# Second layer norm of a decoder layer folded into the feed-forward's down-projection, whose input is transposed raw during the previous phase

### Which function is being tuned?

```
def _layernorm(x, axis=-1, eps=1e-05):
    m = jnp.mean(x, axis=axis, keepdims=True)
    v = jnp.var(x, axis=axis, keepdims=True)
    return (x - m) / jnp.sqrt(v + eps)
...
def _L0_ffn_ref(x, router_w, A, B):
    flat = x.reshape(-1, D)
    logits = flat @ router_w.T
    topk_vals, topk_idx = jax.lax.top_k(logits, TOP_K)
    ...
    gates = jax.nn.softmax(sparse, axis=-1)
    mid = jnp.einsum('tf,erf->ter', flat, A)
    all_deltas = jnp.einsum('ter,eor->teo', mid, B) * LORA_SCALE
    delta = jnp.einsum('te,teo->to', gates, all_deltas)
...
x = _layernorm(x + _L0_attn_ref(x, ...), axis=-1)
x = _layernorm(x + _L0_xattn_ref(x, ctx_4096, ctx_4096, ...), axis=-1)
x = _layernorm(x + _L0_ffn_ref(x, L0_ffn_router_w, L0_ffn_A, L0_ffn_B), axis=-1)
```

### What does the change do?

`x2` is no longer normalised before it is transposed. The transposes of the raw `x2` and their splits go into `linear` of the same element (the last of eight into `heads` of the next), the split parts are held in `ct_part` in place of `t_part`, and the down-projection runs at the end of `linear` and between the key products of head 0. The norm is applied afterwards: the projected 68 columns are scaled by `rstd` and corrected by the mean times the row sums of `ar` (made once), and `x2` itself is scaled as the feed-forward's result is added; its mean part is left out, since the third norm takes a constant of a row away again.

```diff
@@ -38,7 +38,7 @@
             "q": n % 3, "qt": 3 + n % 2, "y": 5 + 2 * (n % 2), "yt": 6,
-            "x2t": (6, 7, 4)[n % 3], "mid": 5, "midt": 3, "gated": 2, "delta": (6, 7, 5, 4)[n % 4]}[stage]
+            "x2t": 6, "rowa": 3, "mid": 5, "midt": 3, "gated": 2, "delta": (6, 7, 5, 4)[n % 4]}[stage]
 
@@ -46,18 +46,18 @@
 
-    ffn_a = [("x2t", j, 0) for j in range(8)] + [("mid", 0, 0)] if ffn else []
-    midt = [("midt", 0, 0)] if ffn else []
+    mid = [("mid", 0, 0)] if ffn else []
+    midt = [("midt", 0, 0)] if ffn else [("rowa", 0, 0)]
     ffn_b = [("gated", 0, 0)] if ffn else []
     ffn_c = [("delta", k, 0) for k in range(8)] if ffn else []
     if not rest:
-        return ffn_a + midt + ffn_b + ffn_c
+        return mid + midt + ffn_b + ffn_c
     deltas = [ffn_c[:CH], ffn_c[CH:]]
 
     def turned(s, *cs):
         return [("et", s, c) for c in cs]
 
-    out = [("qk", 0, 0)] + heads("k", 0, 4) + heads("av", 0, 2) + ffn_a + turned(0, 0, 1) + [("qk", 1, 0)]
+    out = mid + [("qk", 0, 0)] + heads("k", 0, 4) + heads("av", 0, 2) + turned(0, 0, 1) + [("qk", 1, 0)]
     out += midt + [("g", 0, 0)] + turned(0, 2, 3) + ffn_b + heads("k", 1, 4) + heads("mt", 0, 3) + deltas[0]
@@ -65,7 +65,7 @@
         out += [("q", s, 0), ("qt", s, 0)]
-    return out + [(s, p, 0) for p in range(NT_ // 2) for s in ("y", "yt")]
+    return out + [(s, p, 0) for p in range(NT_ // 2) for s in ("y", "yt", "x2t")]
 
...
@@ -437,8 +440,7 @@
             def x2_turned(i, j):
-                pe.wait_ge(ln_done[1], (i - 1) * CH + j // 2 + 1)
-                pe.wait_ge(x2_normed, (i - 1) * CH + j // 2 + 1)
+                pe.wait_ge(*freed(i, "yt", j))
                 free(i, "x2t", j)
@@ -447,19 +449,24 @@
 
-            def x2_down(i):
-
-                for j in range(8):
-                    if j < 6:
-                        x2_turned(i, j + 2)
-                    pe.wait_ge(*freed(i, "x2t", j))
+            def x2_down(i, js):
+
+                for j in js:
+                    pe.wait_ge(*freed(i - 1, "x2t", j))
                     if j == 0:
                         free(i, "mid")
                     for dt in range(2):
                         last = three(bank("mid")[0:ARW, 0:T], lambda p: ar[:, 2 * j + dt, p, :],
-                                     lambda p: t_part[:, j % 2, p, dt * T:(dt + 1) * T],
+                                     lambda p: ct_part[:, 2 * j + dt, p, :],
                                      j == 0 and dt == 0, j == 7 and dt == 1)
                     last.then_inc(mid_used if j < 7 else bank_full[bank_of("mid", 0)], 1)
+
+            def a_sums():
+
+                pe.wait_ge(a_summed, 1)
+                free(0, "rowa")
+                mm(bank("rowa")[:, 0:ARW], cx[:], row_sums[:], start=True,
+                   stop=True).then_inc(bank_full[bank_of("rowa", 0)], 1)
 
@@ -498,14 +505,27 @@
 
+            def y_turned(i, q):
+                pe.wait_ge(*freed(i, "y", q))
+                free(i, "yt", q)
+                for k in range(CT_):
+                    for a in range(2):
+                        o = k * T + a * P
+                        last = nc.tensor.transpose(bank("yt", q)[:, o:o + P],
+                                                   ybuf[:, (2 * q + a) % 4, k * P:(k + 1) * P], ident[:])
+                last.then_inc(bank_full[bank_of("yt", q)], 1)
+
             def linear(i, nxt):
-                for s in range(3, NT_ + 7):
+                for s in range(3, NT_ + 4):
                     if s == 3:
                         mt(i, 3, 0)
                     if s < NT_:
                         q_product(i, s)
                     if s == 3:
                         mt(i, 3, 1)
+                    q, a = divmod(s - 9, 2)
+                    if 0 <= q < 5:
+                        (x2_turned if a else y_turned)(i, q)
                     n = s - 3
@@ -532,18 +552,14 @@
                         last.then_inc(y_made if a == 0 else bank_full[bank_of("y", pair)], 1)
-                    q, a = divmod(s - 8, 2)
-                    if a == 0 and 0 <= q < NT_ // 2:
-                        if q == NT_ // 2 - 1 and nxt is not None:
-                            qk(nxt, 0)
-                        pe.wait_ge(*freed(i, "y", q))
-                        free(i, "yt", q)
-                        for k in range(CT_):
-                            for a in range(2):
-                                o = k * T + a * P
-                                last = nc.tensor.transpose(bank("yt", q)[:, o:o + P],
-                                                           ybuf[:, (2 * q + a) % 4, k * P:(k + 1) * P], ident[:])
-                        last.then_inc(bank_full[bank_of("yt", q)], 1)
+                y_turned(i, 5)
+                if nxt is not None:
+                    qk(nxt, 0)
+                x2_turned(i, 5)
+                y_turned(i, 6)
+                x2_down(i + 1, range(0, 4))
+                x2_turned(i, 6)
+                y_turned(i, 7)
 
@@ -557,12 +573,9 @@
                     pe.wait_ge(wk_ready, 1)
-                kproj(i, 0)
+                kproj(i, 0, [(1, lambda: (x2_turned(i - 1, 7), x2_down(i, range(4, 6)))),
+                             (3, lambda: x2_down(i, range(6, 8)))] if ffn else [])
                 av(i, 0)
-                if ffn:
-                    x2_turned(i, 0)
-                    x2_turned(i, 1)
-                    x2_down(i)
                 turned_first(0)
@@ -571,7 +584,7 @@
                 if not ffn:
-                    pe.wait_ge(late_loaded, 16 * 7)
+                    a_sums()
                 kproj(i, 1, with_delta(0, range(0, 4)))
...
@@ -661,14 +673,18 @@
                 act.wait_ge(*raw_arrived(i, "ct", c))
+                if not (isinstance(i, int) and i == 0):
+                    if c < 3:
+                        act.wait_ge(mid_used, (i - 1) * 7 + 2 * c + 2)
+                    else:
+                        act.wait_ge(*full(i, "mid"))
                 activation(ct_part[:, 4 * c:4 * c + 4, HI, :], raw_slot("ct", c).rearrange("p (k n) -> p k n", k=4),
                            ACT.Copy).then_inc(ct_hi, 1)
 
             def x2t_hi_parts(i, j):
                 act.wait_ge(*full(i, "x2t", j))
-                if j >= 2:
-                    act.wait_ge(mid_used, (i - 1) * 7 + j - 1)
-                activation(t_part[:, j % 2, HI, :], bank("x2t", j)[:, :], ACT.Copy).then_inc(x2t_hi, 1)
+                activation(ct_part[:, 2 * j:2 * j + 2, HI, :], bank("x2t", j)[:, :].rearrange("p (k n) -> p k n", k=2),
+                           ACT.Copy).then_inc(x2t_hi, 1)
 
@@ -720,11 +736,6 @@
 
-            def md_copy(i):
-                act.wait_ge(*full(i, "midt"))
-                activation(md[:], bank("midt")[:, 0:T].rearrange("p (t n) -> p t n", t=CT_)[:, :, 0:ARW],
-                           ACT.Copy).then_inc(bank_free[bank_of("midt", 0)], 1)
-
             def gates_exp(i):
@@ -739,14 +750,6 @@
                            ACT.Copy).then_inc(x1_hi, 1)
-
-            def x2_norm(i, c):
-
-                if c == 0:
-                    act.wait_ge(ln_nmr[1], i)
-                cols = slice(c * 512, (c + 1) * 512)
-                activation(x2[:, 1, cols], x2[:, 1, cols], ACT.Identity, bias=nmr[:, 1, 1:2],
-                           scale=rstd[:, 1, 1:2]).then_inc(x2_normed, 1)
 
@@ -770,6 +773,9 @@
                 for s in range(3, NT_ + 5):
+                    q, a = divmod(s - 10, 2)
+                    if a == 0 and 0 <= q < 6:
+                        x2t_hi_parts(i, q)
                     n = s - 3
@@ -803,35 +809,22 @@
                     tanh(nxt, 0)
+                x2t_hi_parts(i, 6)
+                if nxt is not None:
                     xt_split_hi(nxt, 1)
 
             def heads(i, ffn):
                 ct_split_hi(i, 0)
-                if ffn:
-                    x2_norm(i, 0)
-                    x2_norm(i, 1)
-                    x2t_hi_parts(i, 0)
-                    x2t_hi_parts(i, 1)
-                    x2_norm(i, 2)
-                    x2_norm(i, 3)
-                    x2t_hi_parts(i, 2)
-                    x2t_hi_parts(i, 3)
                 ct_split_hi(i, 1)
                 if ffn:
-                    x2t_hi_parts(i, 4)
-                    x2t_hi_parts(i, 5)
-                    x2t_hi_parts(i, 6)
-                exp_keys(i, 0, [0])
-                if ffn:
-                    x2t_hi_parts(i, 7)
-                exp_keys(i, 0, [1, 2, 3])
+                    x2t_hi_parts(i - 1, 7)
+                exp_keys(i, 0)
                 if ffn:
                     mid_copies(i)
                 et_hi_parts(i, 0, 0)
                 et_hi_parts(i, 0, 1)
                 ct_split_hi(i, 2)
                 if ffn:
-                    md_copy(i)
                     gates_exp(i)
...
@@ -1121,6 +1111,8 @@
                 dve.wait_ge(late_loaded, 16 * 7)
+                v.tensor_reduce(row_sums[:], ar_staged.rearrange("p (n e) -> p e n", n=NT_), AX.X,
```

(103 more changed lines are left out.)

### What does the profiler show before the change?

The page is one execution under the profiler, slowest core; times in us unless marked ns, Lnnn a source line. Parts: engine busy times, 40 slices in busy tenths (PEclk is TensorE's granted clock), DMA queues, the critical chain, the costliest instruction groups (busy, mean ns, idle before and its releaser), DMA issues.

```text
span 2830.5 us, 53621 instructions
## 1 busy us (share of the span) xinstructions
PE 2480.9 (88%) x16002; PEld 2200.2 (78%) x16002; DVE 2368.7 (84%) x4828; ACT 1598.4 (56%) x5058; POOL 1435.1 (51%) x1120
## 2 busy tenths in 40 slices
PE   3898989989898998989989898998988989889895
PEld 3787778788787887778877787887878877878785
DVE  6779888898888978889798888878889788887975
ACT  2384663747557475563746647475574745638463
POOL 5264453645546364464645536355464644636441
PEclk8899999999999999999999999999999999999997
DMA  5011121112212021121211212022120211211100
GB/s 188 17 57 49 53 97 46 68 38 76 75 46 82 29 84 61 53 83 49 70 47 53 97 46 76 30 76 75 46 87 34 76 60 53 90 46 62 52 31 30
DMA packets 51348, 175.99 MB, mean 62 GB/s; under 512 B 5024, under 2 KB 5152, under 8 KB 46752
## 3 DMA queue, kind: packets, MB, share of 16 engines
q1 hardware_dynamic: 51104, 172.70, 17.4%
HBM read 139.13 MB, written 33.55 MB: 61 GB/s over the span
## 4 chain that ended last, share of the span: by engine, by line
PE 30%; DVE 23%; issue 20%; POOL 17%; ACT 8%; DMA 1%; POOLq 1%; DVEq 0%; ACTq 0%; SPq 0%
PE bank L344 7%; PE bank L346 7%; PE bank L345 7%; POOL e_buf L998 5%; POOL c_part L956 4%; DVE xa L1246 2%; POOL yr L1019 2%; PE bank L488 2%; DVE t_part L1196 2%; DVE xd_part L1146 2%; PE bank L446 2%; DVE xd_part L1152 2%; PE bank L397 2%; POOL xn_part L982 2%; ACT e_buf L682 2%
## 5 line engine op out<-in xcount | busy, mean ns | idle before, releaser
L760 ACT ACTIVATE e_buf<-bank,qmin 128x64 f32<-128x64 f32 x1024 | 311.7, 333 | 165.5 <-DVE e_buf L1323 165.5
L344 PE MATMUL bank<-ct_part,t_part 128*128 128x256 f32 x1024 | 316.3, 309 | 84.9 <-DVE t_part L1196 84.9
L344 PE MATMUL bank<-m_part,t_part 128*128 128x256 f32 x1024 | 313.3, 306 | 48.8 <-DVE t_part L1370 48.1
L998 POOL TENSOR_TENSOR e_buf<-e_buf,qrden 128x512 f32<-128x512 f32 x256 | 269.7, 1057 | 103.7 <-DVE qrden L1338 97.7
L346 PE MATMUL bank<-ct_part,t_part 128*128 128x256 f32 x1024 | 297.7, 291 | 0.0
L345 PE MATMUL bank<-ct_part,t_part 128*128 128x256 f32 x1024 | 297.0, 290 | 0.0
L346 PE MATMUL bank<-m_part,t_part 128*128 128x256 f32 x1024 | 289.0, 282 | 0.0
L345 PE MATMUL bank<-m_part,t_part 128*128 128x256 f32 x1024 | 288.7, 282 | 0.0
L693 ACT ACTIVATE t_part<-bank 128x512 fp32r<-128x512 f32 x256 | 149.9, 599 | 238.6 <-PE bank L346 224.7
L344 PEld LDWEIGHTS bank<-ct_part,t_part 128*128 128x128 f32 x1024 | 202.6, 198 | 95.3 <-DVE t_part L1196 72.5
L943 POOL TENSOR_TENSOR xt_part<-raw,xt_part 128x512 fp32r<-128x512 f32 x128 | 169.3, 1327 | 190.7 <-DVE xd_part L1152 129.6
(11 more groups left out here) (165 smaller groups left out, 8594.4 us busy)
## 6 DMA issues: line engine op xcount, KB each, us to landing
raw<-in_xt SPq DMA_DIRECT2D x64, 512.0 KB, 3.5
raw<-in_ctx SPq DMA_DIRECT2D x64, 512.0 KB, 4.6
xa<-in_x SPq DMA_DIRECT2D x64, 512.0 KB, 3.7
raw<-in_ctxt SPq DMA_DIRECT2D x64, 512.0 KB, 3.3
out<-x SPq DMA_DIRECT2D x32, 1024.0 KB, 3.8
vb<-in_bv_v SPq DMA_DIRECT2D x1, 1024.0 KB, 7.9
x<-in_bt SPq DMA_DIRECT2D x1, 1024.0 KB, 8.7
x<-in_art SPq DMA_DIRECT2D x1, 544.0 KB, 7.8
```

Source lines behind the costliest of these rows:

```text
L344: mm(dst, stat(HI), mov(HI), start=first, stop=False)
L760: one = activation(e_buf[:, o + h * LD:o + (h + 1) * LD], bank("q", s)[:, h * LD:(h + 1) * LD], ACT.Exp, bias=qmin[:, s % 2, h:h + 1], sca ...
L998: tt(v, v, qrden[:, n % 2, :].unsqueeze(2).to_broadcast([P, LH, LD]), ALU.mult).then_inc(q_norm, 1)
```

### What were the times without the change?

| | |
|---|---|
| time, median of 3 runs | 2838.09 us (2831.87 to 2845.87) |
| span of the profiled execution | 2830.5 us |
| TensorE matmul busy | 2480.9 us, 88% |
| VectorE busy | 2368.7 us, 84% |
| ScalarE busy | 1598.4 us, 56% |
| GpSimd busy | 1435.1 us, 51% |
| chain that ended last | PE 30%, DVE 23%, issue 20%, POOL 17%, ACT 8% |

### Did it help?

Change in run time: +2.5%.

The changed kernel takes 2913.27 us (median of 4 runs, 2911.40 to 2915.31) where the kernel before takes 2837.01 us on the same chip: a ratio of 1.0249, 95% interval 1.0212 to 1.0285. It is slower. The profiled execution has a span of 2910.6 us against 2830.5.

The account below looks back on a forecast made before the run. TensorE was taken to bound the linear phase, VectorE's norm the next element's head. Per element 7.4 us gained less 1.8 given back leaves 5.6; times 15, 84 us: 2838 - 84 = 2754 us, range 2705 to 2812.

Parts of the forecast that it names:

- The waits for the norm go: Head of each element: TensorE's waits of 4.3 and 1.7 us and 1.4 us of slow clock go, 7.4 us together.
- The clock's share: Slow stretch at the next element's head: 3.43 us at 0.40 below full clock, 1.4 us per element, would go.
- I give back 1.8 us: Linear phase, per element: estimated cost of seven copies on ScalarE, 0.73 us free in 8, and one bank serving both transposes.
- The named way to the other side: Linear phase: copies and subtractions enter TensorE's queue, 9.0 us against 7.4, giving 2862 us; chance of slower 0.07.
- seven new links: Seven of eight splits moved into the linear phase, each could put copy and subtraction, 0.595 + 0.686 us, into TensorE's queue.

### Why was the prediction wrong?

**The main cause.** The change is slower because the transposes of `x2`, and the splits that follow them, were moved into queues where they wait for late things and other work waits for them. The same fold with the transposes left at their old place takes 2772.35 us, 1.9% under the kernel before (ratio 0.9806); with the move it is 2.5% over (2913.27 us, 1.0249). Each taken against the kernel before on its own chip, the move costs 4.4%, about 125 us; the profiled spans, 2773.2 and 2910.6 us, are 137 us apart, and in them a batch element takes 177.5 instead of 168.0 us: 3.7 us in the linear phase, 4.5 us between it and the first key transpose of head 0, 1.5 us behind that, 9.6 us in all before rounding.

**"The waits for the norm go": right for the norm, not for the rest.** The forecast had TensorE's 4.3 us for the norm, its 1.7 us ahead of the attention product and 1.4 us of lost clock leave, 7.4 us per element. The norm's is gone: with the fold alone, 3.4 us per element of waiting ahead of the transposes went. The 1.7 us were a wait for the last sum in `x2`, not for the norm; the changed kernel waits 1.5 us for that same sum ahead of its eighth transpose. The clock's share was not won: the hole at the head of the changed kernel's `heads` (1648 to 1652 us), with 0.14 us of matmuls, is followed by 8 us at 0.57 and 0.58 (the kernel before has 4 us at 0.60), and the mean granted clock is 0.957 against 0.962. Of the chip's two levels, 1.2 and 2.4 GHz, that is mostly the lower. With the fold alone 3.9 us per element came in, not 7.4: the wait ahead of the attention product stayed there as it was.

**"I give back 1.8 us": this step failed.** That one term stood for everything the new place would cost, as ScalarE's lack of room and the shared bank. It measured 9.6 us in the traces (8.4 us by the times, 125 us over 15 elements). The gain it had to be paid from was 3.9 us, so that an element became 5.7 us longer. Its two named parts are real but not the larger half: the linear phase, where ScalarE and one bank were feared, grew by 3.7 us, of which 2.0 us are matmul time that only moved there; and with other banks for the last transposes the whole kernel came down by about 12 us, give or take 15.

**What the term left out** is the order of the queues between the last y product and the keys' exponentials. The last sum in `x2`, on which the norm's root and the next loads wait, comes 15.3 us after the last y product where it came 11.2 us after it before, behind the work that was moved in. The eighth transposed piece is copied by ScalarE behind the copy of a context piece whose load is issued late, because GpSimd takes a root first that waits for the whole of `x2`. VectorE waits 7.18 us for that copy with the keys' last minima behind it, and then spends 1.86 us on an operation of 128x2 that is held up beside GpSimd. The minimum is ready 29.8 us after the linear phase's last product against 28.1 before, although VectorE does less work; the first key transpose comes at 31.3 us against 31.1. So the norm's removal was all spent here. With ScalarE's two copies exchanged, nothing else, the minimum was ready at 22.0 us and 38 us came back, give or take 15 (ratio 1.0115). With three banks in place of one for the last transposes too, it was 77 us (0.9979), and with GpSimd's root behind its subtraction as well the ratio was 0.9915, still 1.1% over the fold alone. The root moved alone gave nothing (1.0298): TensorE's wait of 5.4 us in the down-projection went, but the last sum came 2.0 us later and the exponentials only 0.9 us earlier. That is the behaviour of queues that go strictly in order. The Trainium skill, "PSUM — Partial Sum Buffer", section "Engine vs sequencer instructions", says that the queues of ScalarE, VectorE and GpSimd are strict FIFO; the trace agrees, VectorE idle for 7.18 us though the key products for the two minima behind were done at 1647.44 us, 5.4 us before it went on.

**The named way to the other side** was that each of seven new links puts copy and subtraction into TensorE's queue: 9.0 us and 2862 us. The sign was right; the mechanism was not. Up to the last y product TensorE was idle only 1.7 us more, and the added waits there are for the sums in `x2`, not for copy and subtraction; the links cost 2.8 us of waiting in the tail behind it; and the eighth link, which was not among the seven, waited 5.4 us. That 2862 lies nearer to 2913 than the forecast does is luck. The prediction argues from shares of busy time, with a chance of 0.07 for slower; it follows none of the queues of ScalarE, GpSimd and the loads around the handover.

**Open.** With the copies exchanged, the feed-forward's second product waited 36.9 us instead of 6.1 over the whole run and the first key transposes 36.3 instead of 2.2 us for the exponentials; how much of what did not come back is due to each was not separated. The move also brought `ct_part` as buffer in place of `t_part`, which ties the pieces to the context's copies; no run changes that alone. What makes up the 1.1% that the best ordering tried still lacks is argued from waits (8.2 us per element for the sums in `x2`, and 3.7 us more linear phase), not shown by a run. Making the last sums in `x2` earlier on VectorE was not tried.

### What carries over to other kernels?

Moving work out of a hole into another phase is two changes: the saving, and a new place in every queue it touches. For each moved piece write down what stands ahead of it and what stands behind it on each engine, down to the loads and what sets their buffers free; here one copy behind a late load held up ScalarE, VectorE and TensorE. Make the saving first at the old place: here it was worth 1.9% alone, and the move turned it into a loss. A wait that vanishes is no gain by itself: the down-projection's vanished with the root moved, and the time stayed.

### What did the runs show of the hardware?

VectorE's tiny operations can take many times their usual time beside a GpSimd operation. The two products of row sums and means (128x68) take 0.42 us together in the changed kernel and 2.51 us in the kernel with the root moved, where they fall into GpSimd's subtraction, which runs from 1651.38 for 2.39 us:

```profile
1651.38 2.39 POOL L954 TENSOR_TENSOR ct_part<-raw,ct_part 128x1024 fp32r<-128x1024 f32 x1
```

The changed kernel has such a case too. Its operation of 128x2 at L1256 takes 1.86 us from 1653.41, and the same operation takes 0.15 us in the kernel with the fold alone, where no GpSimd operation runs beside it. It ends at 1655.27, GpSimd's subtraction at 1655.26:

```profile
1652.91 2.35 POOL L954 TENSOR_TENSOR ct_part<-raw,ct_part 128x1024 fp32r<-128x1024 f32 x1
```

The Trainium skill, "SBUF — State Buffer", section "Terms", says that VectorE and GpSimd share a port pair that one of them holds for its whole instruction while the other is fully blocked; the traces agree, since VectorE's operations end about when GpSimd's do (1653.99 and 1653.77 with the root moved, 1655.27 and 1655.26 in the changed kernel). A change of GpSimd's order thus moves the price of VectorE's small operations too.
